# The compressed-attention stage of a two-layer decoder kernel: norms from the projected rows, more units in flight, another order of work

**Profile.** The page is one execution under the profiler, slowest core; times in us unless marked ns, Lnnn a source line. Parts: engine busy times, 40 slices in busy tenths (PEclk is TensorE's granted clock), DMA queues, the critical chain, the costliest instruction groups (busy, mean ns, idle before and its releaser), DMA issues. The chain is left out here.

```text
span 257.3 us, 4475 instructions; the slowest of 8 cores (254.9 to 257.3 us)
## 1 busy us (share of the span) xinstructions
PE 226.7 (88%) x1831; PEld 165.1 (64%) x1831; DVE 140.0 (54%) x304; ACT 116.2 (45%) x215; POOL 52.1 (20%) x52
## 2 busy tenths in 40 slices
PE   3999997999999999899996684989999799988990
PEld 2544554668776666885763452768888598754980
DVE  1457578847667915554596439355521526734344
ACT  1022453344325625665375557076634354443450
POOL 1866064920000000000000000030413041292000
PEclk9999999999999999999999886599999999999996
DMA  7999910008998990000000003600000000000001
GB/s 190 309 341 330 317 40 4 0 0 290 281 323 280 308 290 31 0 0 4 3 2 0 3 0 125 214 1 0 3 0 0 0 3 0 4 3 0 0 0 41
DMA packets 3459, 24.05 MB, mean 93 GB/s; under 512 B 528, under 2 KB 1008, under 8 KB 2160
## 3 DMA queue, kind: packets, MB, share of 16 engines
q1 hardware_dynamic: 3440, 23.78, 29.0%
HBM read 23.50 MB, written 0.26 MB: 92 GB/s over the span
## 5 line engine op out<-in xcount | busy, mean ns | idle before, releaser
L911 ACT ACTIVATE S<-ps 128x512 f32<-128x512 f32 x36 | 21.3, 592 | 38.7 <-PE ps L424 13.2
L378 POOL TENSOR_TENSOR S_r<-S,S_r 128x1024 fp32r<-128x1024 f32 x4 | 9.4, 2358 | 132.9 <-ACT S_r L1146 132.9
L450 PE MATMUL ps<-S,VT 128*64 128x256 f32 x256 | 31.7, 386 | 2.4 <-DVE S L1222 1.5
L450 PEld LDWEIGHTS ps<-S,VT 128*64 128x64 f32 x256 | 16.9, 136 | 13.4 <-issue 3.6
L686 PE MATMUL ps<-HL_r,S_r 128*128 128x256 f32 x136 | 18.2, 283 | 1.7 <-DVE OT L1409 0.9
L686 PEld LDWEIGHTS ps<-HL_r,S_r 128*128 128x128 f32 x136 | 16.9, 189 | 2.5 <-issue 1.4
L525 PEld LDWEIGHTS ps<-S 128*64 128x64 f32 x384 | 14.5, 158 | 4.1 <-issue 4.1
L525 PE MATMUL ps<-S 128*64 128x64 f32 (+1 forms) x384 | 16.1, 247 | 0.1
L489 PE MATMUL ps<-first,S 128*128 128x256 f32 x64 | 15.0, 386 | 0.2 <-ACT first L915 0.2
L546 PE MATMUL ps<-S,PT 128*64 128x256 f32 x128 | 15.1, 383 | 0.0
L1000 ACT ACTIVATE OT<-S 128x512 f32<-128x512 f32 x15 | 8.9, 622 | 12.8 <-DVE S L1376 12.8
(11 more groups left out here) (197 smaller groups left out, 441.6 us busy)
## 6 DMA issues: line engine op xcount, KB each, us to landing
S<-in_x_q SPq DMA_DIRECT2D x2, 2048.0 KB, 17.5
S<-in_x SPq DMA_DIRECT2D x1, 3072.0 KB, 12.7
S<-in_l_o SPq DMA_DIRECT2D x1, 3072.0 KB, 25.2
S<-in_x_o SPq DMA_DIRECT2D x2, 1024.0 KB, 16.7
S<-in_l_comp SPq DMA_DIRECT2D x1, 2048.0 KB, 14.4
S<-in_f SPq DMA_DIRECT2D x1, 2048.0 KB, 9.5
S<-in_x_k SPq DMA_DIRECT2D x2, 512.0 KB, 8.4
S<-in_x_v SPq DMA_DIRECT2D x1, 1024.0 KB, 13.2
```

Source lines behind the costliest of these rows:

```text
L378: g.tensor_tensor(x1q_lo[:, :, cut], x1q_w[:, :, cut], x1q_hi[:, :, cut].bitcast(F32), ALU.subtract).then_inc(q1_wlo, 1)
L450: last = mm(ps[64 * l:64 * l + 64, b, j * D:(j + 1) * D], x, o_w[:, 2 * p + l, :], start=True, stop=True, skip_group_check=True)
L911: act_(dst, bank(b), ACT.Copy).then_inc(step_free[b], 1)
```

**Timings so far.**

- time, median of 3 runs: 259.86 us
- profiled execution: its own time: 259.32 us
- profiled execution: span of the slowest core: 257.3 us
- TensorE matmul busy in the span: 226.7 us (88%)
- VectorE, ScalarE, GpSimd busy: 140.0, 116.2, 52.1 us
- mean granted TensorE clock of that core: 0.964
- products of a unit, from first to last of four units: 126.99 to 143.18 us
- VectorE for one unit's turn: 0.69 + 0.68 + 1.40 us
- ScalarE for one unit's plain copy: 1.19 to 1.20 us
- ScalarE for one copy of a half of v1: 0.58 us
- TensorE for one half of v1 (8 matmul instructions): 1.08 us
- TensorE in 134 to 137, 137 to 140, 140 to 143, 143 to 146 us: busy 1.85, 2.32, 2.38, 0.68 us, clock 1.00
- granted clock in 146 to 149, 155 to 158, 164 to 167 us: 0.57, 0.78, 0.52

**Task.**

```
q    = rmsnorm(rope(h @ Wq_c @ Wq_up)) * q_norm_w        # 16 heads of 128; rope turns 64 of the 128
k_sw = rmsnorm(rope(h @ Wk)) * k_norm_w ; v_sw = h @ Wv
ck   = rmsnorm(h in blocks of 16 @ W_comp) * k_norm_w     # 4 compressed keys, also used as values
c_out  = softmax([q ck^T * scale | sink]) without the sink @ ck      # blocks that ended before
sw_out = softmax([50*tanh(q k_sw^T * scale / 50) | sink]) without the sink @ v_sw   # causal
out  = (c_out + sw_out, in 4 groups of 4 heads) @ Wg[group], then @ Wo
```

**Modification.**

- The squares are taken from the projected rows in PSUM, not from the finished queries: `plain_copy` squares the qn bank and the new `turned_squares` the qr bank, before the turn; `turned_sums` sums them with a new 0/1 matrix `picks` (two sums of 64 rows each). The scales then fill 64 rows, not 128.
- The steps of the units have fixed banks: unit 0 in 0, 1, 7, unit 1 in 4, 5, 3, unit 2 in 0, 1, 7, unit 3 in 4, 5, 0.
- The v1 products that stood ahead of and between the units (group 3's first product, pairs 4 and 5) and after them (pairs 6 and 7) move: pair 4's first half behind the third sum, pairs 4 and 5 behind the scores of units 0 and 1, pairs 6 and 7 behind the first transposes. Their copies move among ScalarE and VectorE too.
- On VectorE the keys are finished after `rotate(1)` and before `rotate(2)`; on ScalarE an exp table is loaded by hand after the scales; the conversions of the last weights (f1) go from one for each unit to none, none, two, two.

The core of the diff:

```diff
-    late += turned1(0) + turned1(1) + valued1(0) + turned1(2) + valued1(1) + turned1(3) + valued1(2)[0:2]
-    rope = []
-    for u in range(NU):
-        rope += [("qr", u), ("qp", u), ("qn", u)] + ([BESIDE[u]] if u in BESIDE else [])
-    rope += valued1(3)
+    late += turned1(0) + turned1(1) + valued1(0) + turned1(2) + valued1(1)
+    rope = [(name, u) for u in range(NU) for name in ("qr", "qp", "qn")]
+    behind = [("v1", 4, 0), ("va", 0), ("v1", 4, 1), ("v1", 5, 0), ("vt1", 3), ("v1", 5, 1)] + valued1(3)
     rest = [("k1", i) for i in range(4)] + [("q1", i) for i in range(NP)]
-    steps, uses, at = early + late + rope + rest, {}, {}
-    threes = {name: (0, 1, 7)[n % 3] for n, name in enumerate(rope)}
+    steps, uses, at = early + late + rope + behind + rest, {}, {}
+    fixed = dict(KEY_BANK)
+    fixed.update(zip(rope, (0, 1, 7, 4, 5, 3, 0, 1, 7, 4, 5, 0)))
+    fixed.update(zip(behind, (1, 0, 7, 1, 0, 7, 1, 0, 1, 7)))
...
     for n, name in enumerate(steps):
-        b = KEY_BANK[name] if name in KEY_BANK else threes[name] if name in threes else (0, 1, 7)[n % 3] if n < len(early) else n % 2
+        b = fixed[name] if name in fixed else (0, 1, 7)[n % 3] if n < len(early) else n % 2
...
+
+LAST_V1 = {b: max((n for n in STEPS if n[0] == "v1" and STEP_AT[n][1] == b), key=STEPS.index) for b in (0, 1, 7)}
...
+            def turned_sums(u):
+
+                wait_copied(pe, "qr", u)
+                wait_copied(pe, "qn", u)
+                if u == 0:
+                    pe.wait_ge(const_g, 7)
+                    pe.wait_ge(y_read, 4)
+                for i in range(2):
+                    for a in range(2):
+                        last = mm(ps[32 * a:32 * a + 32, scale_bank(2), 0:CN], picks[:, i, 3 - u:35 - u], SQ1[:, u % 2, i, a, :],
+                                  start=u == 0 and i == 0, stop=u == NU - 1 and i == 1, skip_group_check=True)
+                last.then_inc(q_sum, 1)
...
-            turned1(3)
-            values1_pair(4)
-
...
                 pe.wait_ge(rope_done, 2 * u + 2)
-                wait_copied(pe, "qn", u)
+                pe.wait_ge(plain_done, 2 * u + 2)
                 if u == 0:
                     pe.wait_ge(l_keys, 4)
-                    pe.wait_ge(l_v, 1)
+                    wait_copied(pe, "qn", 1)
...
+                if u == 1:
+                    wait_copied(pe, "qr", NU - 1)
+                    wait_copied(pe, "qp", NU - 1)
...
-            for u in range(NU):
-                rope_pair(u)
-                plain(u)
-                if u in BESIDE:
-                    _, p, half = BESIDE[u]
-                    values_out("v1", p, half, x1o_w, p // 2, True)
-                if u == 0:
-                    values3()
-                if u == 1:
-                    pe.wait_ge(l_ckv, 1)
-                    pe.wait_ge(l_kcp, 1)
-                    pe.transpose(ps[:, 3, 0:16], ckv, ident[0:16, 0:16]).then_inc(l_ckT, 1)
-                if u >= 1:
-                    square_sums(1, u - 1)
+            rope_pair(0)
+            plain(0)
+            pe.wait_ge(l_ksq, 1)
+            mm(ps[:, 2, 0:CN], ones[:], l1k, start=True, stop=True).then_inc(l_ksum, 1)
+            rope_pair(1)
+            plain(1)
+            turned_sums(0)
+            rope_pair(2)
+            plain(2)
+            pe.wait_ge(l_ckv, 1)
+            pe.wait_ge(l_kln, 1)
+            pe.transpose(ps[:, 2, CN:CN + 16], ckv, ident[0:16, 0:16]).then_inc(l_ckT, 1)
+            turned_sums(1)
+            rope_pair(3)
+            plain(3)
+            turned_sums(2)
+            values_out("v1", 4, 0, x1o_w, 2, True)
+            turned_sums(NU - 1)
             score3(0)
+            values3()
             score3(1)
-            square_sums(1, NU - 1)
...
-                    wait_copied(pe, "v1", NP - 1, 1)
+                    wait_copied(pe, *LAST_V1[7])
...
-            values_out("v1", NP - 2, 0, x1o_w, (NP - 2) // 2, True)
             query_scales(2)
-            values_out("v1", NP - 2, 1, x1o_w, (NP - 2) // 2, True)
-            values1_pair(NP - 1)
+            values_out("v1", 4, 1, x1o_w, 2, True)
+            values_out("v1", 5, 0, x1o_w, 2, True)
+            turned1(3)
+            values_out("v1", 5, 1, x1o_w, 2, True)
...
+                if u == 0:
+                    values1_pair(6)
+                    values1_pair(7)
...
-            turned1(3)
-            values_copy("v1", 4, 0)
-            values_copy("v1", 4, 1)
...
@@ -1082,32 +1110,39 @@
                 act.wait_ge(step_mm, n + 1)
                 for q, rows in ((0, slice(64, P)), (1, slice(0, 64))):
                     h = 4 * u + 2 * q
-                    cp = act_(qT[rows, h:h + 2, :].rearrange("p h n -> p (h n)"), ps[rows, b, :], ACT.Copy)
-                cp.then_inc(step_free[b], 1)
+                    act_(qT[rows, h:h + 2, :].rearrange("p h n -> p (h n)"), ps[rows, b, :], ACT.Copy).then_inc(plain_done, 1)
+                if u >= 2:
+                    act.wait_ge(q_sum, NU + u - 1)
+                act_(SQ1[:, u % 2, 1].rearrange("p a m -> p (a m)"), bank(b), ACT.Square).then_inc(step_free[b], 1)
+
+            def turned_squares(u):
+
+                _, b, _ = STEP_AT["qr", u]
+                act.wait_ge(rot_read, u + 1)
+                act_(SQ1[:, u % 2, 0].rearrange("p a m -> p (a m)"), bank(b), ACT.Square).then_inc(step_free[b], 1)
...
             act_(l1k, ps[:, 3, 0:CN], ACT.Square).then_inc(l_ksq, 1)
             plain_copy(0)
+            turned_squares(0)
...
-            for u in range(NU):
-                if u + 1 < NU:
-                    plain_copy(u + 1)
-                for i in (2 * u, 2 * u + 1):
-                    squares(1, i)
-                if u + 1 in BESIDE:
-                    values_copy(*BESIDE[u + 1])
-            q_scales(2, 1.0, eps6b[:, 0:1])
+            for u in range(1, NU):
+                plain_copy(u)
+                turned_squares(u)
+            values_copy("v1", 4, 0)
+            q_scales(2, 1.0, eps6b)
+            act.preload_act_table_set("exp_and_others")
...
-            for u in range(2):
-                exp3(u)
-                values_copy("v1", 6 + u, 1)
+            exp3(0)
+            values_copy("v1", 5, 0)
+            turned1(3)
+            exp3(1)
...
+                if u == 0:
+                    values_copy("v1", 6, 0)
+                    values_copy("v1", 7, 0)
+                    values_copy("v1", 7, 1)
...
-                act.wait_ge(d_f1, 32)
-                part = f1_f32[:, 1024 * u:1024 * u + 1024]
-                act_(part, part.bitcast(I32), ACT.Identity, bias=minus128[:, 0:1]).then_inc(f1_int, 1)
-            act_(f1_tail[0:64], f1_tail[0:64].bitcast(I32), ACT.Identity, bias=minus128[0:64, 0:1]).then_inc(f1_int, 1)
+                if u == 2:
+                    act.wait_ge(d_f1, 32)
+                for c in ((), (), (0, 1), (2, 3))[u]:
+                    part = f1_f32[:, 1024 * c:1024 * c + 1024]
+                    act_(part, part.bitcast(I32), ACT.Identity, bias=minus128).then_inc(f1_int, 1)
...
-                straight.then_inc(step_free[b], 1)
+                straight.then_inc(rot_read, 1)
...
             rotate(0)
-            v.wait_ge(l_vmm, 1)
-            v.tensor_copy(vals[0:T, :, :].rearrange("p b n -> p (b n)"), ps[0:T, 4, :]).then_inc(l_v, 1)
+            rotate(1)
...
-            rotate(1)
...
-            rotate(2)
             v.wait_ge(l_ckT, 1)
-            ts_(keysT[:, :, T:W1], ps[:, 3, 0:16].rearrange("p (b n) -> p b n", n=NB), qw_c, None, ALU.mult).then_inc(l_keys, 1)
...
+            rotate(2)
             rotate(3)
+            b = step_wait(("va", 0))
+            v.tensor_copy(vals[0:T, :, :].rearrange("p b n -> p (b n)"), ps[0:T, b, :]).then_inc(step_free[b], 1)
             query_scales(2)
...
             front3(0)
+            values_copy("v1", 4, 1)
             compressed3(0)
             front3(1)
-            values_copy("v1", 6, 0)
             back3(0)
             compressed3(1)
-            values_copy("v1", 7, 0)
+            values_copy("v1", 5, 1)
+            values_copy("v1", 6, 1)
```

More of the change, by code:

```diff
@@ L43 @@
 FF1P = 6 * P
-BESIDE = {1: ("v1", 5, 0), 2: ("v1", 5, 1)}
 KEY_BANK = {("kt0", 2): 4, ("kt0", 3): 5, ("kt0", 6): 4, ("kt0", 7): 5}
@@ L145, in build @@
         pick = sb("pick", [P, 64])
+        picks = sb("picks", [P, 2, 36])
         vmask8 = sb("vmask8", [P, NT, T], U8)
@@ L161, in build @@
         cks = sb("cks", [16, 4])
-        eps5, eps6, eps6b, minus128 = (sb(n, [P, 1]) for n in ("eps5", "eps6", "eps6b", "minus128"))
+        eps = sb("eps", [P, 4])
+        eps5, eps6, eps6b, minus128 = (eps[:, i:i + 1] for i in range(4))
         ps = ctx.enter_context(nc.psum_tensor("ps", [P, 8, 512], F32))
@@ L208, in build @@
         SQ = view(OT, 0, 2, 4, CN)
+        SQ1 = OT[:].rearrange("p (s i a m) -> p s i a m", s=2, i=2, a=2)
         silu_b = view(OT, 0, 2, CN)
         OTu = OT[:].rearrange("p (s t h m) -> p s t h m", s=2, t=NT, h=4)
```

(100 more changed lines are left out.)

**After the run.** Run time went down by 3.0%.

The changed kernel takes 252.3 us (median of 6 runs, 251.33 to 252.67), the kernel before on the same chip 260.0 us (259.67 to 260.37): a ratio of 0.970, 95% interval 0.967 to 0.973, so 7.7 us faster. The profiled execution has a span of 250.1 us against 257.3 us.

The account below looks back on a forecast made before the run. TensorE was taken to bound the kernel, waiting and then running slowly in the unit stage. About 11 us gained at the second weighing, less 1 us for gaps and clock, gave 259.9 - 10 = 249.9 us, range 246.8 to 253.8.

Parts of the forecast that it names:

- The squares' tie to the turn, and the banks, hold TensorE in each unit: Unit stage: TensorE waits for ScalarE's squares in every unit; untied and starting 2.4 us earlier, last sum near 140 us.
- The first multiplication of scores by scales near 142.5 us: VectorE after the last sum: scores are first multiplied by scales near 142.5 us, against 152.28 before.
- Softmax and values after it: After that multiplication: softmax (5.4 us before) and one VectorE copy bring transposes to about 148.5; four v1 halves fill TensorE.
- Pairs 6 and 7 take 4 us, the first weighing is at full clock near 153 us: Behind the first transposes: pairs 6 and 7 (4 us) cover ScalarE's copy; first weighing near 153, 8 us earlier.
- The second weighing gains 11 us: First to second weighing: at full clock 7.5 us against 11.6, so the second weighing gains about 11 us.
- The gain is kept to the end: Behind the second weighing: TensorE nearly gapless, gain kept; 1 us taken off for gaps and lower clock.
- The way to the other side: Unit stage: copies and bank waits hold TensorE, clock low, moved v1 products delay weighing 3 us; 262 us, slower 0.03.

**Why the prediction was right, and where it was too high.**

The main cause of the measured gain of 7.7 us: TensorE waits less from the product for the compressed query to the second weighing of values, 3.06 us in place of 9.97, and because it waits less its clock stays up, 0.96 in place of 0.87 on average; the stretch is 42.79 us long in place of 51.98. Of these 9.2 us 6.9 are idle time. The other 2.3 are busy time, of which the higher clock gave back about 4 (an estimate: the four sums of squares themselves take 1.7 us more). It needs the new source of the squares and the added banks at once. About 0.8 us of the idle time went another way: a conversion of the last weights no longer stands on ScalarE ahead of the second weighing, and the wait there fell from 1.16 to 0.33 us; no run varies that alone. With only the squares taken from the finished queries again the kernel took 1.006 of the time before, with only the old three banks 0.998. With the values nearly in their old order it kept most of the gain (0.978), and with the new order of the values alone in the old kernel it was slower (1.032), though only through a load that then came too late; without it that kernel would be near its old time (an estimate).

- **The squares' tie to the turn, and the banks, hold TensorE in each unit.** Right as to the mechanism. The last sum was forecast near 140 us and came at 139.55, partly by luck: TensorE reached the product for the compressed query 1.5 us later than before, since it waited longer for its first weights, and took 2 us less from there than forecast. The prediction also misread the row that it started from. The sum at 145.51 us before the change, with the 2.32 us wait, was the third; the last stood at 149.62 without a wait, behind two units' scores of 3.6 us that now follow it. The forecast time doesn't rest on this, since it is added up from the weighings.
- **The first multiplication of scores by scales near 142.5 us.** Wrong by 2.6 us, it came at 145.11. This is the term that was mis-sized most: 2.5 us from the last sum to the multiplication, which measured 5.6. ScalarE had the scales at 141.6 us, but in TensorE's own order their transposes stand behind both units' scores and the window's values, which the new order puts there. These began at 140.54 us and take 3.8 us, so the transposes started at 144.32.
- **Softmax and values after it.** Nearly right: 5.4 us from that multiplication to the transposes in 150.47, forecast 6.0.
- **Pairs 6 and 7 take 4 us, the first weighing is at full clock near 153 us.** It was at full clock (1.99 us) but came at 156.76 us, 2.0 us late by the terms above and 1.8 by this one. On this core the two pairs took 5.36 us, since the clock had fallen to 0.51 behind a wait of 1.86 us ahead of the transposes; on core 0 of the same run they took 3.73. With 1.1 us of useful work moved into that wait the kernel took 0.962 of the time before, and on all eight cores the weighing started within 4.55 us of the transposes.
- **The second weighing gains 11 us.** It gained 7.7. Step by step against the forecast: last sum 0.5 us earlier, from there to the first multiplication 3.1 longer (the order just told), to the transposes 0.6 shorter, to the first weighing 1.8 longer (1.6 of it clock), together 3.8 us; from the first to the second weighing 7.87 us, forecast 7.5 against 11.6 before. By its own terms (153 + 7.5) the prediction should have said 11.8 us and not 11, and 249 us in place of 249.9; the slip brought it a little nearer to the measured time.
- **The gain is kept to the end.** Right: 0.5 us was lost behind the stretch, 1 us was allowed for it and for the clock together.
- **The way to the other side**, waits as long as before together with the values moved away, did not come true, but two runs show that it is real in part. With the squares taken from the finished queries again the kernel ended at 1.006. With the new order of the values alone the first weighing came 2.0 us later than before, counted from the product for the compressed query.

The forecast had counted the clock where it was low before the change, from the first weighing on (7.5 us in place of 11.6). It did not see that the units, which ran at 1.00 before, depend on it as well. The new order of the values takes the filler out of them; in the two runs where the squares still came from the finished queries without it, TensorE waited 2.1 to 2.8 us in each of three units and the clock fell there. Products without use put into these waits, with all waits for results left as they were, brought the kernel from 1.006 to 0.985 of the time before.

By the Trainium skill, "TensorE: Matmul & The Clock Gate", section "What's actually happening", the array's clock is gated to half or full rate by how busy the engine has been; in the kernels measured for it nothing between was seen. The traces agree: stretches within a low phase show 0.50 and full ones 1.00, as in the kernel with the squares taken from the finished queries again (0.50 from 134 to 149 us, 1.00 from 152 to 158); a value between is a mean over both. On core 5 of the kernel with the old three banks, at 0.61 in the stretch from 128 to 134 us and 0.65 in the next, a sum of squares took 1.92 us at 131.97, as at 0.50, and 1.06 us at 137.25, as at 1.00.

**What to carry to other kernels.**

Price a wait of TensorE twice, as idle time and as what follows if the clock falls behind it, and read the second from a stretch of the trace that runs at 0.50. Filler work that is moved away must leave no wait behind, so test the parts of a combined change alone: here new squares and more banks, each without the other, were worth nothing (0.998 and 1.006). When such a test comes out slower, see in its trace whether the part did it, or something that the part left in its old place, as the late load did here. When an engine with a fixed order gets its result late, look at what stands ahead of the instruction in its own stream before looking at the engine that feeds it.

**What the runs showed that was not expected.**

- The same wait brings the clock down on some cores and not on others, in one execution of one program: behind a wait of 1.86 to 1.88 us on three of eight cores, for 1.6 us each. With the old three banks, two cores of one die took 44.64 and 46.82 us for the same stretch, and others up to 50.1. The time is the slowest core's. The three cores on which the clock fell show a mean clock of 0.986 or 0.987 and the others 0.992 or more. In each of the six runs of the changed kernel the slowest core was one at 0.985 to 0.988, so most likely the fall was paid for every time (a trace exists of one of them). The Trainium skill's page "TensorE: Matmul & The Clock Gate", section "What's actually happening", says that the window in which activity is measured runs freely and isn't tied to the kernel, so that the moment of a switch varies; this fits, but no run here shows the window itself.
- Added products made a kernel faster by 2.1% of the time before (1.006 to 0.985), with the work that they stood beside unchanged.
- A sum of squares from the projected rows takes 1.06 us at full clock and one from finished queries 0.64 us, with the same eight products of 128x256: four such sums are 1.7 us of TensorE's time that the change adds. The new one writes two groups of 32 rows in turn, the old one four; that this is the reason was only argued, no run varies it.
